# A state-space decoder layer: the sums over the states of a chunk by accumulating transfers instead of GpSimd additions

## What was changed

The 64 additions of `add_up` become transfers that GpSimd issues. Each reads the buffer hb of a state (128 partitions x 8 KB, 1 MB), adds it to the sum y as it goes, and counts 16 on the semaphore `y_added` when it has landed; GpSimd issues it and goes on. The waits for `y_added` stand where they stood, in units of 16: ahead of the next `dbu` that writes a buffer, ahead of the next sum, and ahead of the gate. Between a `dbu` and an `add_up` the order of GpSimd's program is the same.

```diff
@@ def dbu(c, n)
                 k = state_no(c, n)
-                wait(pool, y_added, k - HB + 1)
+                wait(pool, y_added, 16 * (k - HB + 1))
                 pool.wait_ge(u_ready, c + 1)
@@ def add_up(c, n)
                 pool.wait_ge(slot_free, ch_done(c, n))
                 if n == 0:
                     pool.wait_ge(y_init, MB * (c + 1))
-                wait(pool, y_added, state_no(c, n))
-                nc.gpsimd.tensor_tensor(y[:, c % 2], y[:, c % 2], hb[:, state_no(c, n) % HB],
-                                        ALU.add).then_inc(y_added, 1)
+                wait(pool, y_added, 16 * state_no(c, n))
+                pool.dma_start(y[:, c % 2], hb[:, state_no(c, n) % HB], accum_op=ALU.add).then_inc(y_added, 16)
@@ def gate(c)
-                dve.wait_ge(y_added, NS * (c + 1))
+                dve.wait_ge(y_added, 16 * NS * (c + 1))
                 dve.wait_ge(zg_ready, c + 1)
```

## What the kernel has to compute

```python
delta = jax.nn.softplus(delta @ W_dt + b_dt)
A = -jnp.exp(A_log)
deltaA = jnp.exp(jnp.einsum('bld,dn->bldn', delta, A))
deltaB_u = jnp.einsum('bld,bln,bld->bldn', delta, Bm, xc)
def step(h, inp):
    dA_t, dBu_t, C_t = inp
    h = dA_t * h + dBu_t
    y_t = jnp.einsum('bn,bdn->bd', C_t, h)
    return (h, y_t)
...
y = y + xc * D
y = y * jax.nn.silu(z)
return y @ W_out
```

## Baseline

| what | before |
|---|---|
| time, median of 2 runs | 1285.32 us (1283.72 to 1286.91) |
| profiled execution, its own time | 1283.09 us |
| its span | 1281.0 us |
| PE busy | 1122.4 us (88%) |
| DVE busy | 819.4 us (64%) |
| ACT busy | 685.7 us (54%) |
| POOL busy | 848.0 us (66%) |
| software DMA queue (q0), share of 16 engines | 3.9% |
| mean granted clock of TensorE | 0.924 |

### One profiled run, no edit

How to read it: one execution, slowest core, us unless ns; L and a number is a source line. 1 busy time by engine, 2 the same in 40 slices (tenths; PEclk the granted TensorE clock), 3 DMA queues, 4 the chain that set the end, 5 groups by cost and what they waited for, 6 DMA issues and landing times. The chain is left out here.

```text
span 1281.0 us, 16698 instructions
## 1 busy us (share of the span) xinstructions
PE 1122.4 (88%) x4650; PEld 741.4 (58%) x4651; DVE 819.4 (64%) x1240; ACT 685.7 (54%) x1335; POOL 848.0 (66%) x420
## 2 busy tenths in 40 slices
PE   6999987998998998998998996677842999999998
PEld 3445444455456446446445544345531999999997
DVE  2004868988988998889989879995526222222222
ACT  2247883773873773784684684552310544444442
POOL 0006979988979979979979889893203355555553
PEclk9999978988988988988989989789975999999999
DMA  5016555211323312223312223200990111111111
GB/s 160 17 56 191 134 152 159 51 45 55 99 67 99 99 34 67 98 68 99 98 35 66 66 56 110 82 17 17 346 256 23 42 50 53 49 53 52 53 54 29
DMA packets 77832, 107.55 MB, mean 84 GB/s; under 512 B 14836, under 2 KB 51449, under 8 KB 76624
## 3 DMA queue, kind: packets, MB, share of 16 engines
q1 hardware_dynamic: 70912, 90.86, 23.9%
q0 software_dynamic: 5616, 14.43, 3.9%
q10 hardware_dynamic: 1248, 1.60, 0.3%
HBM read 85.63 MB, written 22.15 MB: 84 GB/s over the span
## 5 line engine op out<-in xcount | busy, mean ns | idle before, releaser
L506 POOL TENSOR_TENSOR arena<-arena 128x2048 f32<-128x2048 f32 x64 | 290.0, 4532 | 30.3 <-issue 17.9
L496 POOL TENSOR_TENSOR arena<-arena 128x2048 f32<-128x2048 f32 x64 | 303.7, 4752 | 2.8
L1298 PE MATMUL mm<-arena 128*128 128x512 f32 x512 | 225.2, 592 | 0.4 <-ACT arena L693 0.3
L672 ACT ACTIVATE decay_banks<-arena,a_neg 128x512 f32<-128x512 f32 x256 | 173.7, 688 | 43.1 <-DVE arena L1002 38.7
L993 DVE TENSOR_TENSOR_SCAN decay_banks<-decay_banks,arena 128x512 f32<-128x512 f32 x128 | 151.8, 1216 | 27.4 <-ACT decay_banks L672 16.6
L1002 DVE TENSOR_TENSOR arena<-decay_banks,arena 128x512 f32<-128x512 f32 x256 | 166.2, 674 | 0.0
L1298 PEld LDWEIGHTS mm<-arena 128*128 128x128 f32 x512 | 95.8, 189 | 113.6 <-issue 111.3
L993 DVE TENSOR_TENSOR_SCAN decay_banks<-decay_banks,carry,arena 128x512 f32<-128x512 f32 x128 | 158.9, 1272 | 1.5 <-ACT decay_banks L672 1.4
L1334 PE MATMUL pa<-g_att,xn2T 128*128 128x512 f32 x256 | 139.7, 697 | 12.1 <-DVE probs L1020 11.3
L1777 PE MATMUL mm<-arena,hidT 128*128 x624 | 141.2, 379 | 0.8 <-DVE ys L1818 0.8
L1777 PEld LDWEIGHTS mm<-arena,hidT 128*128 128x128 f32 x624 | 115.5, 190 | 15.3 <-issue 1.2
(11 more groups left out here) (169 smaller groups left out, 1717.4 us busy)
## 6 DMA issues: line engine op xcount, KB each, us to landing
arena<-bc_dram SPq DMA_DIRECT2D x64, 512.0 KB, 4.9
arena<-in_L_ffn_w SPq DMA_DIRECT2D x16, 1024.0 KB, 12.6
xa<-in_x SPq DMA_DIRECT2D x8, 512.0 KB, 3.6
xr<-in_x SPq DMA_DIRECT2D x8, 512.0 KB, 5.5
g_dram<-probs SPq DMA_DIRECT2D x16, 256.0 KB, 3.3
u_dram<-probsT SPq DMA_DIRECT2D x8, 512.0 KB, 4.6
g_att<-g_dram SPq DMA_DIRECT2D x4, 1024.0 KB, 4.8
u_att<-u_dram SPq DMA_DIRECT2D x4, 1024.0 KB, 5.6
```

What stands on the lines that cost most here:

```text
L496: nc.gpsimd.tensor_tensor(hb[:, k % HB], u, ring[:, n % RING, 0:1, :].broadcast_to([P, MB, T]), ALU.mult).then_inc(dbu_ready, 1)
L506: nc.gpsimd.tensor_tensor(y[:, c % 2], y[:, c % 2], hb[:, state_no(c, n) % HB], ALU.add).then_inc(y_added, 1)
L672: nc.scalar.activation(slot_bank(i), delta[:, c % 2, m], ACT.Exp, scale=a_neg[:, m, n:n + 1]).then_inc(slot_full, 1)
L1298: last = nc.tensor.matmul(dst[:], w_conv[:, tap, k, m * P:(m + 1) * P], xnT[:, k, (f % 2) * T + tap:(f % 2) * T + tap + T], start=(tap + k ...
```

## Timing with the edit

Run time went up by 8.9%.

The kernel with the transfers took 1399.68 us (median of 2 runs, 1397.95 to 1401.42) against 1285.32 us before: +114.4 us, a ratio of 1.089 with a 95% interval of 1.0808 to 1.0972. The profiled execution's span grew from 1281.0 to 1399.3 us, 118.3 us. The steady chunk, read from one product u to the next, grew from 99.1 to 113.7 us. All seven stretches between the eight u grew, by 9.3 to 19.0 us, and TensorE's first instruction of the experts' loop starts at 1103.3 instead of 986.1 us: 117 of the 118 us are lost in the chunks' part.

What follows compares the result with a forecast made beforehand. GpSimd, standing until transfers land, was taken to bound the kernel: its chunk 48 + 76 - 15 = 109 us, with waits about 117 instead of 99; eight chunks about +145 us, a few more for TensorE's idle: 1440 us, range 1330 to 1620.

Steps and rivals of the forecast that it cites:

- The main step: GpSimd's products: nearly each takes over the buffer of the addition just ahead, so GpSimd stands still until that transfer lands.
- GpSimd's chunk: GpSimd's time per steady chunk: 48 + 76 - 15 = 109 us, with some 8 us of waits about 117 instead of 99.
- L: Time from the start of a transfer's issue on GpSimd to its landing, about 9.5 us, waited for eight times a chunk.
- 8 us for the accumulation: Estimated landing of an accumulating transfer, which reads two tiles and writes one; a plain 1 MB transfer lands in 4.8 us.
- 1.0 for the issue: Estimated 1.0 us for GpSimd to make a transfer's descriptors, as for the indirect stores.
- 0.5 for the ring loads: Some 0.5 us added to each landing for the ring loads of 0.5 MB beside it.
- 61 us a chunk for issues and landings: GpSimd's added time per chunk: eight times L, 76 us, less about 15 us of other work meanwhile.
- what GpSimd does meanwhile: GpSimd's work during landings: one scaling (1.9), u with two scalings (8.3) and a product (4.5), about 15 us a chunk.
- GpSimd's other waits: GpSimd's present waits for VectorE, some 8 us a chunk, raising its chunk from 109 to about 117 us.
- its 155 us: Whole forecast loss: about +145 us over eight chunks, and a few more for TensorE's idle, giving 1440 us.
- The strongest way to the other side: If an accumulating transfer is no slower than a plain one, L is near 6, GpSimd's chunk 81 us plus waits: 1260 us.
- the 96 us: Chunk length, about 96 us, at which TensorE and VectorE would bound the kernel if L were near 6.

## Review

### Why the prediction was right, and where it was off

The kernel became slower because a sum made by an accumulating transfer lands 7.8 us after its issue, where the addition took GpSimd 4.53 us, and because in this order of GpSimd's program almost every landing is waited for, by the next product, the next sum or the gate. With transfers that only copy, and so land after 5.2 us, the loss fell from +114 to +17 us. With a fourth buffer and the last two sums as additions, so that neither products nor the gate stood behind a fresh transfer, 48 of the 64 transfers were left and the time was that of the kernel before, 1.0006 (0.9975 to 1.0037).

**The main step: GpSimd stands at the product behind each sum.** The prediction said that with three buffers nearly every product takes over the buffer of the sum just issued, free on one engine and a wait for the landing afterwards. That held. In a steady chunk, from one product u to the next, GpSimd was busy 56.88 us instead of 86.24 (-29.4: eight additions less, eight issues of 0.87 us more) and idle 56.77 us instead of 12.88 (+43.9); the sum, +14.5 us, is the chunk's growth. 37.9 us of the idle time stand ahead of six products and 8.5 ahead of a sum. With a fourth buffer alone the time fell from 1399.7 to 1332.6 us.

**How the wait reaches the chunk.** The prediction took GpSimd's chunk for the kernel's and did not say by which waits the delay gets to TensorE, which is busy 92.4 of the 99.1 us before. The waits show two ways, and the main cause of the measured loss lies in them. TensorE stood 62.0 us of the trace, against 4.4, until GpSimd had scaled probabilities, which in its program come behind the waiting products; and 81.2 us, against 33.9, for the gate, which waits for the last sum. That is 105 of the 118 us by which the trace grew. With only the first five sums as transfers the two were 70.2 and 35.0 us; with only the last three, 4.7 and 83.7; with a fourth buffer, 5.9 and 79.1; with a fourth buffer and the last two sums as additions, 5.4 and 32.3. So the products' waits cost time by the first way and the last sums' by the second.

**The size of a transfer.** The prediction had L, from issue to landing, as 8 us for the accumulation, 1.0 for the issue and 0.5 for the ring loads, 9.5 in all. The 8 us were close: the median landing was 7.8, and that counts from the issue's start, so the 1.0 us of the issue should not have been added. In the steady chunk the seven sums that were waited for held the next instruction back by 7.0 to 10.7 us from their issue, 8.4 in the mean. That term was mis-sized by 1.1 us. The prediction had 61 us a chunk for issues and landings, net of what GpSimd does meanwhile; measured were 46.4 us of idle time and 6.9 of issues, 53.2. GpSimd's other waits, put at 8 us, measured 10.4, and one product lasted 6.62 us instead of 4.53; so the chunk came to 113.65 us instead of 117, and the time to 1399.7 instead of 1440 us, within the range.

**What it left out: the gate.** The prediction counted GpSimd alone. But the chunk's last two sums are chained, and the gate waits for the second: VectorE stood 11.7 us there in a steady chunk, in program order and ahead of the next chunk's scans, against 1.3 before. From VectorE's last work ahead of the gate (436.5 us) to the gate's end (450.5) the chunk spent 14.0 us, against 7.9 before (396.2 to 404.2), although the gate itself fell from 6.58 to 2.29 us. With only the last three sums as transfers, which leaves that and few other waits, the kernel was 44 us slower; with only the first five, which leaves five product waits (33.2 us a chunk), 81 us. So the 114 us are two delays that overlap a little, with the products' the larger. That the total came as near as it did is in part luck: the prediction put all of its 155 us on GpSimd's waits; those of five products alone cost 81, and the gate, at nothing in the sum, some 44.

**The strongest way to the other side** was that an accumulating transfer might be no slower than a plain one, L near 6, and then 1260 us. It failed on its condition, 7.8 against 5.2 us. And the price set on it was wrong as well: with transfers that only copy the kernel took 1298.75 us, slower than before by 1.1%. The chunk did not shrink to the 96 us that were to be TensorE's and VectorE's bound: with copies GpSimd was busy 52.6 us of a steady chunk, TensorE 90.5 and VectorE 89.3, and it still lasted 99.0 us. What holds it there was not tried; TensorE waited 5.3 us of it for the gate, against 3.7 before.

**Traffic** was given half a microsecond in a sum's landing, for the ring loads beside it, and no price of its own. No run measured the half microsecond. Other transfers did land later (the ring loads after 5.4 us instead of 4.9, the loads of `g_att` after 6.9 instead of 4.8), but with 48 transfers of the sums, 23.4% of the DMA engines' time, four buffers and no fresh landing in front of products and gate, the kernel was as fast as before.

Two pages of the Trainium skill bear on the size. The Trainium skill's "Collectives: The Full Stack" (Part 3, The bandwidth ceiling) says that a reduction in the DMA engines is slower than a copy because it reads two sources, not because of the adding, and gives a measured ratio of 1.93, there between the bandwidths of two collectives. The ratio here is like it, though no run shows the reason: the queue of GpSimd took 27.6% of 1399.3 us with accumulation and 17.2% of 1298.8 us with copies; less the 50 us of the experts' loop (3.9% of 1281.0 us, before), that is 336 and 173 us for 64 transfers, a ratio of 1.94. The Trainium skill's "DMA: Bandwidth & Descriptors" (Anatomy of one DMA) fits a transfer of GpSimd's queue by 2.0 us and bytes over 436e3; for 1 MB that is 4.4 us, an estimate from that page, and 6.8, an estimate too, with the second term doubled. The shortest landings here were 4.4 us for a copy and 6.9 for an accumulation, so these agree; the medians, 5.2 and 7.8, lie higher.

### What to carry to other kernels

Moving work from an engine to a transfer takes away its busy time and puts a landing in its place. Here that cost 114 us where the landing was waited for, and nothing where other work stood between most issues and whoever needed the result; it brought a gain in no run, for the engine relieved was not what set the chunk's length: with GpSimd busy 52.6 us of a chunk instead of 86.2, in the kernel with copies, the chunk still lasted 99 us. Before doing so, go through the issuing engine's program and count which waits, for reused buffers, for the next link of a chain and for the consumer at the end, will meet a transfer just issued: here six products, one sum and the gate in a steady chunk of eight states. Then look at what those engines hold up in turn: here the scaling of the probabilities behind the products, and the projection behind the gate. One more buffer gave back 67 of the 114 us with landings no faster, and a landing of 5.2 us instead of 7.8 gave back 97.

### What the runs showed of the hardware

An accumulating transfer of 1 MB within SBUF landed in 6.9 to 11.4 us (median 7.8), a plain one in 4.4 to 8.1 (5.2); their issues took GpSimd 0.87 and 0.58 us in the mean. With the fourth buffer, where a product runs beside most transfers, the accumulating landing's median was 9.1 us; whether the product, or other traffic at that time, lengthens it was not tried.

VectorE's gate, whose two inputs and output lie in SBUF, lasted 2.29 us while GpSimd stood still, 6.58 beside GpSimd's work as it was before, and, in the kernel with additions and a store behind each, 11.58 to 11.60 where two products ran back to back beside it and 16.03 beside three instructions; after the change it was a product of GpSimd, 6.62 us instead of 4.53, that was drawn out beside the gate. The Trainium skill's page "SBUF — State Buffer" (Who interferes with whom) says that a VectorE instruction with two SBUF inputs and a GpSimd instruction that reads SBUF exclude each other for a whole instruction, and that the one issued first goes ahead. The gate's durations agree with the exclusion: 2.29 and 4.5 are 6.8, 2.29 and two products of 4.5 are 11.3. That the first goes ahead agrees with the 6.58 us gate, which starts 0.09 us behind a product of GpSimd, and with the 2.29 us gate after the change, which starts 0.05 us ahead of the product drawn out; it is not seen in the 11.58 us gate, which is recorded as starting 0.46 us ahead of the first product and ends after the second.

TensorE's mean granted clock in the steady chunk went from 0.93 to 0.88 of full speed, a blend of its two levels, with TensorE idle more; its own busy time there grew only from 92.4 to 93.8 us.
